# Expert scales of a routed layer: two products on high and low halves in 72 contraction rows

## The edit

Both scale weights go into one tile of 72 used rows: the values are loaded three times, to rows 0, 32 and 64, into a zeroed buffer; ScalarE copies the buffer to `float32r`, and VectorE replaces rows 64 to 71 by what that rounding left over. The routing weights are laid out over 72 columns to match (rounded, remainder, rounded), transposed as before, and both products are then `float32r` with 72 contraction rows.

```diff
-        in_sc = sb("in_sc", [NE, D])
-        out_sc = sb("out_sc", [NE, D])
+        scales = sb("scales", [P, 2, D], F32R)
+        raw_scales = sb("raw_scales", [P, 2, D])
...
-        route = sb("route", [P, NE])
-        routeT = sb("routeT", [NE, P])
+        route = sb("route", [P, KS])                      # KS = 72
+        routeT = sb("routeT", [P, P], F32R)
...                                                        # SyncE
-            sp.dma_start(in_sc[:], d["in_sc"]).then_inc(weights_in, 16)
-            sp.dma_start(out_sc[:], d["out_sc"]).then_inc(weights_in, 16)
+            sp.wait_ge(scales_zero, 1)
+            for at in PLACES:                              # 0, 32, 64
+                for n, name in enumerate(("in_sc", "out_sc")):
+                    sp.dma_start(raw_scales[at:at + NE, n, :], d[name]).then_inc(weights_in, 16)
...                                                        # GpSimd
+            nc.gpsimd.memset(raw_scales[:], 0.0).then_inc(scales_zero, 1)
+            nc.gpsimd.memset(route[:], 0.0).then_inc(route_zero, 1)
...                                                        # TensorE
-                    pe.transpose(psF[0:NE, 0:P], route[:], t["ident"][:]).then_inc(routeT_mm, 1)
+                    pe.transpose(psF[0:KS, 0:P], route[:], t["ident"][:]).then_inc(routeT_mm, 1)
...
+                    if zero(tile):
+                        pe.wait_ge(scales_ready, 1)
-                        mm = pe.matmul(psF[:, c * P:(c + 1) * P], in_sc[:, c * P:(c + 1) * P], routeT[:],
+                        mm = pe.matmul(psF[:, c * P:(c + 1) * P], scales[0:KS, 0, c * P:(c + 1) * P], routeT[0:KS, :],
...
-                    pe.matmul(psF[:], routeT[:], out_sc[:], start=True, stop=True).then_inc(out_mm, 1)
+                    pe.matmul(psF[:], routeT[0:KS, :], scales[0:KS, 1, :], start=True, stop=True).then_inc(out_mm, 1)
...                                                        # ScalarE, per tile and once
-                    nc.scalar.activation(routeT[:], psF[0:NE, 0:P], ACT.Copy).then_inc(routeT_ready, 1)
+                    nc.scalar.activation(routeT[0:KS, :], psF[0:KS, 0:P], ACT.Copy).then_inc(routeT_ready, 1)
...
+            act.wait_ge(weights_in, 16 * 8)
+            nc.scalar.activation(scales[0:KS, :, :], raw_scales[0:KS, :, :], ACT.Copy).then_inc(scales_high, 1)
...                                                        # VectorE, once and per tile
+            dve.wait_ge(scales_high, 1)
+            low_at = slice(PLACES[2], KS)
+            nc.vector.tensor_tensor(scales[low_at, :, :], raw_scales[low_at, :, :], scales[low_at, :, :].bitcast(F32),
+                                    ALU.subtract).then_inc(scales_ready, 1)
+            dve.wait_ge(route_zero, 1)
...
-                    nc.vector.tensor_scalar(route[:], rex[:], rrec[:, 0:1], None, ALU.mult).then_inc(route_ready, 1)
+                    twice = route[:].rearrange("p (a e) -> p a e", e=NE)[:, 0:KS // NE:PLACES[2] // NE, :]
+                    nc.vector.tensor_scalar(twice.bitcast(F32R), rex[:].unsqueeze(1).to_broadcast([P, 2, NE]),
+                                            rrec[:, 0:1], None, ALU.mult).then_inc(route_high, 1)
+                    dve.wait_ge(route_high, tile + 1)
+                    nc.vector.scalar_tensor_tensor(out=route[:, PLACES[1]:PLACES[1] + NE].bitcast(F32R), in0=rex[:],
+                                                   scalar=rrec[:, 0:1], in1=route[:, 0:NE],
+                                                   op0=ALU.mult, op1=ALU.subtract).then_inc(route_ready, 1)
```

More of the change, by code:

```diff
@@ L1271, in output_ffn @@
     WR = WO_PIECE
+    PLACES = (0, 32, 64)
+    KS = PLACES[2] + NE
     with ExitStack() as ctx:
@@ L1317, in output_ffn @@
         sign_ready = sem("o_sign_ready")
+        scales_zero = sem("o_scales_zero")
+        scales_high = sem("o_scales_high")
+        scales_ready = sem("o_scales_ready")
+        route_zero = sem("o_route_zero")
+        route_high = sem("o_route_high")
         oT_high = sem("o_oT_high")
@@ L1407, in _ @@
         def _(pool):
-            pool.wait_ge(weights_in, 16 * 4)
+            nc.gpsimd.memset(raw_scales[:], 0.0).then_inc(scales_zero, 1)
+            nc.gpsimd.memset(route[:], 0.0).then_inc(route_zero, 1)
+            pool.wait_ge(weights_in, 16 * 8)
             def add(tile):
@@ L1476, in _ @@
                 product(0, 0, k)
-            pe.wait_ge(weights_in, 16 * 4)
+            pe.wait_ge(weights_in, 16 * 8)
             def body(tile, u):
```

## What the kernel has to compute

```python
o = o.reshape(bsz, seqlen, HQ * D)                 # 32 heads of 128
xf = jnp.einsum('bse,de->bsd', o, Wo).reshape(-1, H)   # H = 512

router_logits = xf @ gate_w.T                      # 8 experts
routing = softmax(router_logits, axis=1)
in_scale = routing @ in_channel_scale              # (rows x 8) @ (8 x 512)
out_scale = routing @ out_channel_scale
wb = sign(weight)
out = xf * in_scale @ wb.T * out_scale + bias
x = x + out
```

## Where the time went without the edit

| what | value |
|---|---|
| time, median of 3 runs | 2667.81 us (2665.62 to 2669.73) |
| profiled execution: time | 2662.13 us |
| profiled execution: span | 2660.3 us |
| granted TensorE clock, mean of the span | 0.99 |
| TensorE matmul busy | 2557.5 us (96%) |
| VectorE busy | 1308.5 us (49%) |
| ScalarE busy | 1330.4 us (50%) |
| GpSimd busy | 756.4 us (28%) |

### One profiled run, no edit

The page is one execution under the profiler, slowest core; times in us unless marked ns, Lnnn a source line. Parts: engine busy times, 40 slices in busy tenths (PEclk is TensorE's granted clock), DMA queues, the critical chain, the costliest instruction groups (busy, mean ns, idle before and its releaser), DMA issues. The chain is left out here.

```text
span 2660.3 us, 52451 instructions
## 1 busy us (share of the span) xinstructions
PE 2557.5 (96%) x15138; PEld 2148.1 (81%) x15138; DVE 1308.5 (49%) x3664; ACT 1330.4 (50%) x3855; POOL 756.4 (28%) x724
## 2 busy tenths in 40 slices
PE   6999999999999899999999999999999989999998
PEld 4555887788777798899999999999999877777776
DVE  5434555555530455555565555655555546222321
ACT  2223666666642455565665656656556554322231
POOL 5401777677760122112212211211221110010101
PEclk9999999999999999999999999999999999999999
DMA  3211333333343688888888888888888865232230
GB/s 116 83 55 56 95 95 96 110 95 95 95 135 117 216 268 266 273 274 269 284 268 273 273 274 273 274 278 268 275 279 273 291 213 191 79 102 95 79 118 20
DMA packets 366637, 484.67 MB, mean 182 GB/s; under 512 B 35553, under 2 KB 274401, under 8 KB 363889
## 3 DMA queue, kind: packets, MB, share of 16 engines
q1 hardware_dynamic: 310768, 315.59, 38.0%
q0 software_dynamic: 37376, 134.76, 14.6%
q10 hardware_dynamic: 18432, 33.56, 3.4%
HBM read 391.50 MB, written 92.27 MB: 182 GB/s over the span
## 5 line engine op out<-in xcount | busy, mean ns | idle before, releaser
L1067 PE MATMUL psS<-kst,qst 128*128 128x288 f32 (+1 forms) x2048 | 556.6, 395 | 13.0 <-DMA qst<-qT_dram 10.7
L1100 PE MATMUL psO<-pT,vst 128*128 128x128 f32 x4096 | 540.7, 275 | 0.0
L1215 DVE TENSOR_SCALAR p_sb<-p_sb,rtot 128x512 f32<-128x512 f32 x512 | 264.5, 517 | 536.6 <-PE psS L1067 534.4
L1146 ACT ACTIVATE pT<-psTp 128x512 f32<-128x512 f32 x512 | 305.6, 597 | 402.2 <-PE psTp L1085 377.6
L1100 PEld LDWEIGHTS psO<-pT,vst 128*128 128x128 f32 x4096 | 497.5, 192 | 0.0
L1132 ACT ACTIVATE p_sb<-p_sb,negm 128x544 f32<-128x544 f32 x512 | 383.2, 748 | 101.4 <-DVE negm L1202 72.5
L1067 PEld LDWEIGHTS psS<-kst,qst 128*128 128x128 f32 x2048 | 351.9, 192 | 69.0 <-DMA qst<-qT_dram 7.8
L1202 DVE CUSTOM_DVE_ANT_0 p_sb<-psS,mask 128x544 f32<-128x544 f32 x512 | 366.2, 715 | 6.1 <-PE psS L1067 6.1
L48 PE MATMUL psP<-whi,xThi 128*128 128x512 f32 x768 | 315.5, 411 | 12.5 <-ACT stage L833 8.8
L1085 PE MATMUL psTp<-ident,p_sb 128*128 128x128 f32 x2048 | 307.1, 273 | 0.0
L50 PE MATMUL psP<-whi,xTlo 128*128 128x512 f32 x768 | 302.2, 394 | 0.0
(11 more groups left out here) (178 smaller groups left out, 3351.6 us busy)
## 6 DMA issues: line engine op xcount, KB each, us to landing
kst<-kT_dram SPq DMA_DIRECT2D x1024, 128.0 KB
qT_dram<-stage SPq DMA_DIRECT2D x128, 256.0 KB, 2.3
qst<-qT_dram SPq DMA_DIRECT2D x64, 512.0 KB
oT_dram<-oT ACTq DMA_DIRECT2D x128, 256.0 KB, 4.0
raw<-oT_dram SPq DMA_DIRECT2D x32, 1024.0 KB, 5.9
wraw<-wqkv_dram SPq DMA_DIRECT2D x12, 1024.0 KB, 5.1
kTn_dram<-stage SPq DMA_DIRECT2D x32, 256.0 KB, 2.3
vn_dram<-stage SPq DMA_DIRECT2D x32, 256.0 KB, 2.0
```

The costliest lines, as they stand in the source:

```text
L1067: mm = pe.matmul(psS[l % 2][:, cols].rearrange("p (k n) -> p k n", n=PSIZE), qst[i][:, h * ROWS:(h + 1) * ROWS], kst[i][:, some, h, :], st ...
L1100: mm = pe.matmul(out[:, l % G4, :], vst[i][:, c, h * HD:(h + 1) * HD], pT[l % 4][:, c * P:(c + 1) * P], start=(l % G4 == 0 and c == 0), st ...
L1146: nc.scalar.activation(pT[l % 4][:], psT[l % 2][:], ACT.Copy).then_inc(pT_ready, 1)
L1215: nc.vector.tensor_scalar(p_sb[:, h, 0:L], p_sb[:, h, 0:L], rtot[:, h:h + 1], None, ALU.mult)\
```

## Measured

Change in run time: -1.2%.

| | before | after |
|---|---|---|
| time, median | 2666.72 us (4 runs, the three above and one more, 2661.01 to 2669.73) | 2635.84 us (4 runs, 2629.62 to 2639.27) |
| ratio, 95% interval | | 0.9884 [0.9858, 0.9911] |
| profiled execution: time, span | 2662.13, 2660.3 us | 2629.62, 2627.8 us |
| matmul records of TensorE | 15138 | 15058 |
| period of a steady tile | 27.79 us | 25.99 us |

The account below looks back on a forecast made before the run. TensorE was taken to bound the output stage; 27.9 us over 15 tiles, the last tile's saving and the one-time cost summed to 2667.8 - 29.5, about 2638 us. It predicted 2639 us, range 2632 to 2650.

Parts of the forecast that it names:

- The bound: Output stage: TensorE is the bound, its products in a steady tile follow without waits, so what it no longer executes shortens the tile.
- The size: Steady tile: output product 1.02 us less, four narrow products 0.84 us less; over 15 tiles 15 x 1.86 = 27.9 us.
- The doubt that narrow `float32r` products might be no faster: Input-scale products stay at the plain ones' 1.08 us; saving 15 x about 1.2 us plus tail, 2648 us; three in ten.
- The reason: Steady tile: plain products cost 1.08 and 1.05 us plus a switch back each; `float32r` ones should cost 0.44 and 0.23.
- a switch back costs another 0.20: Steady tile: the product behind a plain scale product takes 0.43 instead of 0.23 us, 0.20 us saved for each group.
- The last tile: Last tile, output product at 2.07 us: 2 to 3 us more saved, less about 0.3 us for the added VectorE step.
- The one-time work: About a microsecond each on ScalarE and VectorE, falling into idle stretches of 3.87 and 4.12 us; counted as 0 to 1 us.
- The way to a slower kernel: Longer router chain makes TensorE stand still 2.5 us in every tile: 16 x 0.6 us lost, 2677 us; slower given 0.02.

## Review

### Why the prediction was right in time and half right in its reason

The change saved 1.80 us in each steady tile of a stage that TensorE bounds: the two products with the scales, and the products delayed behind them, take less of TensorE's time. Some 1.04 to 1.13 us of it come from the format of the two products and 0.67 to 0.76 from their contraction over 72 rows instead of 8. The forecast was 1.86 us a tile, and 2639 us against a measured 2635.84.

**The bound: right.** In a steady tile TensorE waits for nobody, before and after, so its own time went over into the period, the distance from one tile to the next: 27.79 to 25.99 us.

**The size: right.** The output product was to cost 0.23 us and save 1.02 with the delay behind it; it costs 0.23, and by the timeline saves 1.00. For the four narrow products, 0.44 us was forecast by the transposes of the same width; they take 0.40 and save 0.82, where 0.84 was forecast. The doubt that narrow `float32r` products might be no faster (2648 us) did not come true.

**The reason: half wrong.** The prediction took the price of a plain product, and the 0.20 us by which it delays the product behind it ("a switch back costs another 0.20"), for a matter of the format alone. That step failed: a good third of the gain is the rows. Price of each group in a steady tile, by the timelines (from the last product before the group to the second one behind it, less two of 0.23 us):

| | 8 rows, plain | 72 rows, plain | 8 rows, `float32r` | 72 rows, `float32r` |
|---|---|---|---|---|
| four narrow products | 1.28 us | 0.90 us | 0.78 us | 0.46 us |
| output product | 1.24 us | 0.87 us | 0.62 us | 0.24 us |
| period of the tile | 27.79 us | 27.03 us | 26.66 us | 25.99 us |
| time, ratio to before | 1 | 0.9961 | 0.9935 | 0.9884 |

Across the table, 72 rows instead of 8 save 0.32 to 0.38 us at every visit (one group of such products between products over 128 rows), for one product or for four, in either format; so it is a price of the visit, and not of the work in it. The format saves the rest: 0.44 to 0.50 us on the narrow products, 0.62 to 0.63 on the output product. A tile has two visits, so by the periods the rows are worth 0.67 to 0.76 us of the 1.80 and the format 1.04 to 1.13. The second column is the kernel with all of the change but the format (2653.86 us beside 2665.38 of before), the third the kernel with all but the rows, which leaves the remainder terms out of the result (2647.64). What the trace shows of the mechanism is the weight load. With 8 rows the load for the output product, and for the full-height product behind it, starts only when the product itself does; with 72 rows each starts 0.23 us ahead. The narrow products show the same at their first load. With 64 rows, the remainder of the scales left out, the kernel took 2646.15 us and a period of 26.70 us, so 64 rows pay as 8 do, and the price goes away somewhere between 64 and 72. It is not the small load as such: the transpose of the routing weights loads 8 columns over all 128 rows before the change and 72 after, and either load is made ahead, and either transpose costs 0.11 us in the chain:

```profile
2372.35 0.39 PE L50 MATMUL psW<-wohi,oTlo 128*128 128x512 f32 x1
2372.36 0.08 PEld L1455 LDWEIGHTS psF<-ident,route 128*8 128x8 f32 x1
2372.58 0.27 PE L1455 MATMUL psF<-ident,route 128*8 128x128 f32 x1
```

The Trainium skill, page "TensorEngine Tiling (Array Packing)", gives the array heights of 128, 64 and 32 rows in its section "Available Configurations" and says under "Key Properties" that changing the tiling mode drains TensorE. These runs agree: a product of 64 rows pays and one of 72 does not. That the short products were put into a smaller mode is inferred from this and not shown; no row names the mode.

The sum came out because the old price was read from rows with the delay in it, and the new price from neighbours that contract over 128 rows, among which a product over 72 rows pays nothing extra. The prediction gave no reason for that, so this part was luck: had the change kept 8 rows, the same arithmetic would have given the same 2639 us where 2647.64 was measured.

**The last tile: right.** Two to three us less 0.3 for the added VectorE step were forecast; 1.84 were measured. The narrow products there took 1.13 instead of 2.08 us, the output product 0.80 instead of 2.07 and the product behind it 0.43 instead of 0.72, together 2.51 less. The second VectorE step for the routing weights gave back 0.27 us with its wait, and the wider transpose 0.05. The clock gave back another 0.31, which the forecast did not have. In both kernels TensorE had worked only in short bursts between the steps of the router chain (busy for 2.1 us of the 5 from 2609 on, after the change), and the granted clock then fell from 1.00 to 0.50, the lower of its two levels; before the change it rose again at about 2653.9 us, in time for the last two products (0.56 us together instead of 0.87), and after the change it stayed at 0.50 to the end.

**The one-time work: right.** The preparation of the scales, 1.04 us on ScalarE and 1.22 on VectorE, fits into idle stretches of 3.87 and 4.12 us, as forecast. The first of them ends with a transfer of heads; the second ends with ScalarE's exponential, which stands behind the copy that waits for that transfer. The first tile alone shows the longer router chain: from the stage's start to the second tile's transposes 1.43 us was saved, and not the 1.82 that the two products save. Of the 0.4 us less, 0.26 is the longer way from the reciprocal to the transpose of the routing weights (0.75 instead of 0.49 us), for which TensorE does wait there. In steady tiles that step is hidden, as forecast.

**The way to a slower kernel** (TensorE standing still for the longer router chain in every tile) did not come: the two groups save 1.82 us, and the period fell by 1.80.

The two profiles overstate the gain: 4.0 us of the 32.5 between their spans lie ahead of the first remainder of `Wo`, in code that the change leaves alone. The 28.5 us behind that point lie where the change acts; by the medians 30.9 us were gained, where 28.8 were forecast.

### What to carry to other kernels

A short contraction among products of full height is not cheap because it is short: look at when its weight load starts, and price the group from the last neighbour before it to the second one behind. Padding the contraction with zero rows past 64, at the cost of a zeroed tile, is worth trying by itself: here 72 rows instead of 8 were worth 0.3 to 0.4 us for each visit. Some of the 72 rows held the remainder terms; no run had the padding alone. When a change alters two things at once, a right total does not show that the reason was right.

### What the runs showed of the hardware that was not expected

- A product over 8 or 64 rows, or a group of four, between products over 128 rows costs 0.32 to 0.38 us more than the same over 72 rows (the period of a tile with two such visits is 26.66 and 26.70 us instead of 25.99). Its weights, and those of the product behind it, are not loaded ahead. A transpose over 128 rows that loads only 8 columns pays nothing of the kind.
- Four `float32r` products of 128 columns and 72 rows take 0.40 us, 0.10 each; one of 512 columns takes 0.23. The four as plain `float32` over 72 rows take 0.89 and the one 0.86. The granted clock was 1.00 there.
